# First message stage: sums of messages and gathered rows written plainly, in place of an accumulating scatter

**Profile.** One profiled execution on the slowest core, in us unless ns is written; L12 is line 12 of the kernel. 1 busy time (PEld: TensorE's weight loads), 2 busy tenths in 40 slices (PEclk: granted clock), 3 DMA queues, 4 the chain that ended last, 5 costly groups with the idle time before them and its releaser, 6 DMA issues. The chain is left out here.

```text
span 1878.7 us, 30284 instructions
## 1 busy us (share of the span) xinstructions
PE 1473.5 (78%) x7270; PEld 1244.9 (66%) x7270; DVE 1078.2 (57%) x3349; ACT 729.7 (39%) x2014; POOL 1420.4 (76%) x1338
## 2 busy tenths in 40 slices
PE   1938697788777788728888785898979889899794
PEld 1837687777776677625565564787767767777672
DVE  4445575555555555327777774666665665665662
ACT  1524354334334333314555553434333333333331
POOL 1657788888888888866666663588888888888887
PEclk9999798878888878859999998556565555555656
DMA  7999944444444444535555555355556556555555
GB/s 195 296 305 328 310 72 73 73 75 75 73 75 73 73 75 73 68 82 169 162 163 165 166 164 169 95 101 120 114 112 121 112 114 119 112 116 120 110 97 59
DMA packets 148702, 243.05 MB, mean 129 GB/s; under 512 B 21616, under 2 KB 125939, under 8 KB 146608
## 3 DMA queue, kind: packets, MB, share of 16 engines
q0 software_dynamic: 84672, 128.51, 37.8%
q1 hardware_dynamic: 63988, 114.06, 19.0%
HBM read 161.51 MB, written 133.78 MB: 157 GB/s over the span
## 5 line engine op out<-in xcount | busy, mean ns | idle before, releaser
L565 DVE BATCH_NORM_STATS2 layer_parts<-layer_rows 128x6 f32<-128x256 f32 x392 | 137.5, 413 | 476.7 <-DMA layer_rows<-x,layer_src_slot 258.5
L673 POOL DMA_INDIRECT nodes<-layer_msg,layer_dst_slot x196 | 329.1, 1679 | 47.1 <-issue 33.0
L1063 POOL DMA_INDIRECT nodes<-layer_result,layer_out_slot x196 | 318.0, 1622 | 47.7 <-issue 31.7
L754 PEld LDWEIGHTS psum<-layer_sel,layer_prod 128*128 128x128 f32 x1568 | 238.1, 221 | 107.5 <-issue 59.9
L754 PE MATMUL psum<-layer_sel,layer_prod 128*128 128x128 f32 x1568 | 246.9, 309 | 78.4 <-DVE layer_prod L737 78.3
L556 POOL DMA_INDIRECT layer_rows<-nodes,layer_dst_slot x196 | 244.7, 1249 | 73.2 <-issue 58.1
L556 POOL DMA_INDIRECT layer_rows<-x,layer_src_slot x196 | 221.7, 1131 | 82.3 <-issue 60.3
L556 POOL DMA_INDIRECT project_rows<-nodes,project_src_slot x196 | 198.8, 1014 | 86.8 <-issue 63.1
L923 PE MATMUL psum<-w_c_sb,project_turned 128*128 128x264 f32 x784 | 216.8, 400 | 52.5 <-ACT project_turned L956 38.2
L1188 PEld LDWEIGHTS psum<-w_dst_sb,layer_turned 128*128 128x128 f32 x784 | 199.3, 312 | 39.5 <-issue 3.7
L1200 PE MATMUL psum<-layer_weighted,layer_sel 128*128 128x264 f32 x392 | 224.8, 673 | 0.0
(11 more groups left out here) (141 smaller groups left out, 2369.2 us busy)
## 6 DMA issues: line engine op xcount, KB each, us to landing
nodes<-x SPq DMA_DIRECT2D x125, 400.0 KB
wh_rows<-project_wh SPq DMA_DIRECT2D x49, 528.0 KB
layer_wh<-wh_rows SPq DMA_DIRECT2D x49, 528.0 KB
layer_rows<-x,layer_src_slot POOLq DMA_INDIRECT x196
nodes<-layer_msg,layer_dst_slot POOLq DMA_INDIRECT x196
project_rows<-nodes,project_src_slot POOLq DMA_INDIRECT x196
layer_rows<-nodes,layer_dst_slot POOLq DMA_INDIRECT x196
nodes<-layer_result,layer_out_slot POOLq DMA_INDIRECT x196
```

The costliest lines, as they stand in the source:

```text
L565: last = dve.bn_stats(ln.parts[:, slot, u], ln.rows[:, slot, u])
L673: pool.indirect_dma_start(io.nodes, bass.IndirectOffsetOnAxis(ap=dst_slot[:, slot, u:u + 1], axis=0), msg[:, slot, u], None, bounds_check= ...
L754: last = pe.matmul(acc[u % 2][:, c * P:(c + 1) * P], prod[:, q, u, c * P:(c + 1) * P], sel[:, q, 0, u], start=(c == 0), stop=True, skip_gr ...
L1063: pool.indirect_dma_start(io.nodes, bass.IndirectOffsetOnAxis(ap=out_slot[:, slot, u:u + 1], axis=0), result[:, slot, u], None, bounds_che ...
```

**Timings so far.**

| | us |
|---|---|
| median of 3 runs | 1846.32 |
| lowest, highest | 1834.97, 1846.94 |
| span of the profiled execution | 1878.7 |
| DVE busy over the span | 1078.2 (57%) |
| PE busy over the span | 1473.5 (78%) |
| POOL busy over the span | 1420.4 (76%) |
| ACT busy over the span | 729.7 (39%) |

**Computes.**

```python
h = jnp.maximum(_layernorm(x, axis=-1), 0.0)
x = x + _L0_gnn_ref(h, ...)      # gather h[src], message per edge, segment_sum over dst
h = jnp.maximum(_layernorm(x, axis=-1), 0.0)
x = x + _L1_gnn_ref(h, ...)      # attention over the edges of each target, segment_sum over dst
return x
# in _L0_gnn_ref:
src = node_in[edge_src]
messages = msg_ang * msg_rad
agg = jax.ops.segment_sum(messages, edge_dst, num_segments=node_in.shape[0])
return agg / np.float32(np.sqrt(NUM_NEIGHBORS))
```

**Change tried.**

`layer0` gathers a second set of rows from x, those that the tile's sums will be written to (`targets`). VectorE adds `msg` and `targets` into a new tile `moved`, a group at a time, and the scatter writes `moved` to `nodes` with no accumulation. The index column LAST_ROW now holds, for an edge that isn't a run's last, the number of rows of the output in place of a spare row; it lies over the bound, and the bounds check drops that row in the gather as in the scatter. `targets` is set to zero once at the stage's start. The copies of x to `nodes` and the scatter's wait for them stay.

```diff
+SKIP = float(OUT_ROWS)
@@ prepare, VectorE
-            chain(dve.tensor_tensor(work[:], own[:], dummy[:], ALU.subtract))
-            chain(dve.tensor_tensor(work[:], work[:], is_last[:], ALU.mult))
-            chain(dve.tensor_tensor(cols[:, LAST_ROW], work[:], dummy[:], ALU.add))
+            chain(dve.scalar_tensor_tensor(work[:], own[:], -SKIP, is_last[:], ALU.add, ALU.mult))
+            chain(dve.tensor_scalar(cols[:, LAST_ROW], work[:], SKIP, None, ALU.add))
@@ layer0
+        target_slot = sb("target_slot", [P, D, G], I32)
+        targets = sb("targets", [P, D, G, FEAT])
+        moved = sb("moved", [P, D, G, FEAT])
...
@@ layer0, GpSimd
-            out_bound = pool.to_reg(OUT_ROWS - 1)
...
             def copy_targets(g, slot, n):
+                wait_apart(pool, ticks, targets_in[slot], n * 16 * G)
+                pool.tensor_copy(target_slot[:, slot], sh.index[LAST_ROW][:, tiles_of(g)]).then_inc(target_copied, 1)
+
+            def copy_outs(g, slot, n):
                 wait_apart(pool, ticks, scattered[slot], n * 16 * G)
                 pool.tensor_copy(needed_slot[:, slot:slot + 1], sh.copies_needed[:, bass.ds(g, 1)])
                 pool.tensor_copy(dst_slot[:, slot], sh.index[LAST_ROW][:, tiles_of(g)]).then_inc(dst_copied, 1)
+            def gather_target(slot, u):
+                pool.indirect_dma_start(targets[:, slot, u], None, io.x,
+                                        bass.IndirectOffsetOnAxis(ap=target_slot[:, slot, u:u + 1], axis=0),
+                                        bounds_check=ln.bound, oob_is_err=False).then_inc(targets_in[slot], 16)
             def scatter(slot, u):
                 pool.indirect_dma_start(io.nodes, bass.IndirectOffsetOnAxis(ap=dst_slot[:, slot, u:u + 1], axis=0),
-                                        msg[:, slot, u], None, bounds_check=out_bound,
-                                        compute_op=ALU.add).then_inc(scattered[slot], 16)
+                                        moved[:, slot, u], None, bounds_check=ln.bound,
+                                        oob_is_err=False).then_inc(scattered[slot], 16)
...
+                if there(g + 2):
+                    wait_apart(pool, ticks, moved_ready, g - 1)
+                    wait_apart(pool, ticks, target_copied, g + 3)
                 if there(g - 3):
                     wait_apart(pool, ticks, dst_copied, g - 2)
-                    wait_apart(pool, ticks, msg_out, (g - 2) * G)
+                    wait_apart(pool, ticks, moved_ready, g - 2)
...
                 for u in range(G):
                     if there(g + 3):
                         gather_rows(pool, ln, io.x, src_slot[:, near], near, (u,))
+                    if there(g + 2):
+                        gather_target(next_one, u)
                     if u == 1 and there(g + 4):
                         copy_sources(g + 4, slot)
+                    if u == 1 and there(g + 3):
+                        copy_targets(g + 3, *after(slot, n, D, 3))
                     if u == 2 and there(g - 2):
-                        copy_targets(g - 2, *after(slot, n - 1, D, 2))
+                        copy_outs(g - 2, *after(slot, n - 1, D, 2))
                     if there(g - 3):
                         scatter(back, u)
+            pool.memset(targets[:], 0.0).then_inc(targets_cleared, 1)
...
@@ layer0, VectorE
+            def move(g, slot, n):
+                dve.wait_ge(msg_out, (g + 1) * G)
+                dve.wait_ge(targets_in[slot], n * 16 * G + 16 * G)
+                wait_past(dve, scattered[slot], n * 16 * G)
+                dve.tensor_tensor(moved[:, slot], msg[:, slot], targets[:, slot], ALU.add).then_inc(moved_ready, 1)
             def group(g, slot, n):
                 if there(g + 1):
                     statistics(dve, ln, g + 1, *after(slot, n, D), by_act=True)
                 products(g, slot, slot % 2)
+                if there(g - 1):
+                    move(g - 1, *after(slot, n - 1, D, D - 1))
@@ layer0, ScalarE
-                        wait_past(act, scattered[slot], n * 16 * G)
+                        wait_past(act, moved_ready, g - D + 1)
```

More of the change, by code:

```diff
@@ L639, in layer0 @@
         dst_copied = sem("dst_copied")
+        target_copied = sem("target_copied")
+        targets_in = [sem(f"targets_in{s}") for s in range(D)]
+        targets_cleared = sem("targets_cleared")
+        moved_ready = sem("moved_ready")
         scattered = [sem(f"scattered{s}") for s in range(D)]
@@ L670, in copy_targets @@
                 pool.tensor_copy(dst_slot[:, slot], sh.index[LAST_ROW][:, tiles_of(g)]).then_inc(dst_copied, 1)
+            def gather_target(slot, u):
+                pool.indirect_dma_start(targets[:, slot, u], None, io.x,
+                                        bass.IndirectOffsetOnAxis(ap=target_slot[:, slot, u:u + 1], axis=0),
+                                        bounds_check=ln.bound, oob_is_err=False).then_inc(targets_in[slot], 16)
             def scatter(slot, u):
                 pool.indirect_dma_start(io.nodes, bass.IndirectOffsetOnAxis(ap=dst_slot[:, slot, u:u + 1], axis=0),
-                                        msg[:, slot, u], None, bounds_check=out_bound,
-                                        compute_op=ALU.add).then_inc(scattered[slot], 16)
+                                        moved[:, slot, u], None, bounds_check=ln.bound,
+                                        oob_is_err=False).then_inc(scattered[slot], 16)
             def group(g, slot, n):
-                near, back = (slot + 3) % D, (slot + 1) % D
+                near, next_one, back = (slot + 3) % D, (slot + 2) % D, (slot + 1) % D
                 if there(g + 3):
@@ L701, in _ @@
             for g in range(3):
+                copy_targets(g, g, 0)
+            for g in range(3):
                 wait_apart(pool, ticks, src_copied, g + 1)
                 gather_rows(pool, ln, io.x, src_slot[:, g], g)
+            wait_apart(pool, ticks, targets_cleared, 1)
+            for g in range(2):
+                wait_apart(pool, ticks, target_copied, g + 1)
+                for u in range(G):
+                    gather_target(g, u)
             for_groups(pool, D, group)
@@ L742, in group @@
                 products(g, slot, slot % 2)
+                if there(g - 1):
+                    move(g - 1, *after(slot, n - 1, D, D - 1))
             statistics(dve, ln, 0, 0, 0, by_act=True)
             for_groups(dve, D, group)
+            move(NG - 1, (NG - 1) % D, (NG - 1) // D)
         @block.tensor
```

**Outcome.** The kernel now needs 8.4% more time.

| | us |
|---|---|
| before, median of 4 runs | 1840.70 |
| after, median of 4 runs | 1996.05 (1991.32 to 1999.44) |
| ratio, 95% interval | 1.084 (1.079 to 1.088) |
| span of the profiled execution after | 1996.3 |

What follows compares the result with a forecast made beforehand. GpSimd was taken to bound the kernel: 5.8 us more a group less 1.6 us for plain scatters, some 4.2 us, about 205 us over 49 groups. It predicted 2050 us, between 1965 and 2145 us.

Steps and rivals of the forecast that it cites:

- GpSimd bounds the stage: First stage, 300 to 500 us: GpSimd busy 169.3 of 200 us, idle only for issue; a group of four tiles takes 14.46 us.
- A third transfer adds 5.8 us to a group: Target gather in every tile: 4 x 1.38 = 5.5 us a group, about 5.8 us with its index copy and wait.
- The plain scatter gives back 1.6 us a group: Scatter without accumulation: 2.2 us a group back if the gap to gathers is accumulation, nothing if direction; about 1.6 us taken.
- VectorE's addition stays off the path: VectorE's new addition reads four tiles at once; with over 5 us to spare in a group, it adds no time.
- The DMA traffic saved buys nothing: The read saved in the accumulating transfers gains no time, since the DMA engines are 46% busy there.
- The way to no slowdown: Dropped rows shorten two of three transfers to 0.75 us: group near 15 us, kernel about 1865 us; within 1% 0.04, faster 0.03.

**Why the prediction was right, and where a term was too small.**

The prediction was 2050 us, between 1965 and 2145 us, with 0.93 on slower; measured were 1996 us. Its mechanism held; one term of its sum was too small, and others were off by less.

- **GpSimd bounds the stage.** This held. The target gather put into the old kernel, its rows read by nobody, lengthened the kernel by 262 us, and the plain write in place of the accumulating one shortened it by 106 us, where GpSimd's own rows in this stage, busy and idle together, came to 260 us more and 112 us less. Even with plain writes and no gather, where TensorE was busy 87.7 of 100 us and GpSimd 82.2 us, groups followed each other at 12.04 us, the length of GpSimd's chain of transfers and of the issue time before them.
- **A third transfer adds 5.8 us to a group.** Nearly: the gather took 262.5 us over 49 groups with its issue, 5.4 us a group, and its index copy 0.2 us, together 5.6 us.
- **The plain scatter gives back 1.6 us a group.** This is the term that missed most. The prediction allowed for the whole gap between scatter and gather, 2.2 us, or nothing, and took a value between without a run that could tell the two apart. Removing the accumulation alone brought the scatter from 1679 to 1114 ns, and 4 x 0.565 = 2.3 us a group: the gap is all the accumulation, none of it the direction of the transfer. A group grew by 3.1 us (from 14.46 to 17.57 us) in place of 4.2 us, and 49 groups by 152 us. Of the 205 us forecast for 49 groups, this term takes off 32 us and the one before it 11 us; the index copies that were there before and the source gathers became 14 us shorter, which the prediction did not count, and the clearing of the target tile added 3.5 us. That leaves the 151 us of GpSimd's rows.
- **VectorE's addition stays off the path.** Of GpSimd's transfers one waited for it, for 0.3 us, and without it the kernel took 1984.8 us. But it wasn't free: with it GpSimd's transfers took 11.6 us more in all, a cost that the prediction did not name.
- **The DMA traffic saved buys nothing.** This held: the DMA engines fell from 46% to 25% busy in a kernel that got slower. What fell was packets: with the accumulation taken out alone, the profile counts the same 161.51 MB read from DRAM and the same 128.51 MB in GpSimd's DMA queue, in 65,856 packets in place of 84,672.
- **The way to no slowdown, GpSimd's time following the rows really moved.** It did not come about. With three rows in ten dropped in the accumulating scatter and nothing else changed, the transfer took 1693 ns against 1679 ns and the kernel 1837 us against 1842 us; a target gather with no row dropped took 1043 ns against 1035 ns.

The main cause of the outcome is that the change trades 0.57 us for 1.34 us of the engine that sets the pace. It takes 0.57 us of accumulation from each of 196 scatters (111 us of GpSimd's time with the idle time before them) and adds to each tile a gather of 1.04 us with 0.30 us of issue before it (262.5 us). The two halves taken one at a time measured -106 us and +262 us, together +156 us against +155 us measured for the whole. Part of that agreement is chance: both halves in one kernel, without the addition, made +142.5 us. Part of the 14 us between lies in the target gathers, which took 1096 ns on average in the kernel with the accumulating scatter and 1042 ns in the one with the plain one, 10.6 us over 196. Which VectorE instruction is running when a transfer begins is one difference between them, and no run singled it out.

The Trainium skill, "DMA: Bandwidth & Descriptors", section "Anatomy of one DMA — SWDGE (gpsimd) path", calls descriptor generation "small, variable" and puts most of a DMA's fixed 2 us in the write receipt. In this stage the landings overlap: a scatter of the changed kernel lands 2.4 us after its issue (median), and GpSimd begins its next transfer 1.3 us after the one before. What sets the pace is the 1.0 to 1.6 us that GpSimd itself is busy with each indirect transfer of 128 rows. No run here shows how much of that is the generation of descriptors; if it is most of it, it isn't small in this kernel, and the measurement decides.

**What to carry to other kernels.**

Where GpSimd issues indirect transfers end to end, price a change by the number of transfers and their kind, not by bytes: here each costs 1.3 us with its issue, and an accumulating one 1.9 us, whatever rows are dropped, as long as no VectorE instruction with two inputs is running when it begins. An accumulation is worth replacing when the plain write needs no further transfer (0.57 us saved each, 106 us here), and not when the old values must be gathered for it. Moving an addition to an engine with time to spare, and halving the share of the DMA engines, brought nothing while GpSimd set the pace.

**What the runs showed of the hardware.**

**Packets and dropped rows.** All DMA packets from 300 to 700 us, first for the kernel before, then for the one with the dropped rows alone, then for the one with plain writes alone:

```profile
DMA packets 21645, 29.51 MB, mean 74 GB/s; under 512 B 3597, under 2 KB 18061, under 8 KB 21645
```

```profile
DMA packets 21658, 26.18 MB, mean 65 GB/s; under 512 B 6912, under 2 KB 18064, under 8 KB 21658
```

```profile
DMA packets 12726, 34.82 MB, mean 87 GB/s; under 512 B 4240, under 2 KB 4240, under 8 KB 12720
```

With 121 gathers and 144 scatters, the last makes 12720 / 265 = 48 packets to a plain transfer: 4240 / 265 = 16 small ones and 32 of 4 KB, four rows each. GpSimd's DMA queue over the whole execution, packets and MB, for the kernel before and for the one with plain writes alone:

```profile
q0 software_dynamic: 84672, 128.51, 37.8%
q0 software_dynamic: 65856, 128.51, 32.0%
```

The 196 scatters made the difference, (84672 - 65856) / 196 = 96 packets each. So an accumulating scatter makes 48 + 96 = 144 packets: 16 small ones and 128 of one row. Dropping rows took the bytes in the stretch from 29.51 to 26.18 MB and left the packets where they were (21,645 and 21,658): a dropped row still makes a packet, a small one, as those under 512 B rose from 3597 to 6912. GpSimd's time and the packets go together in this: both are alike with and without the dropped rows, and both are smaller without the accumulation. Whether it is the writing of more descriptors that costs the 0.57 us was not tried.

**A transfer that begins while VectorE runs an instruction with two inputs takes longer.** Rows of GpSimd's timeline in the changed kernel, and of VectorE's beside them:

```profile
506.98 1.78 POOL L543 DMA_INDIRECT layer_rows<-x,layer_src_slot  x1 [0.31 <-issue]
509.06 1.00 POOL L670 DMA_INDIRECT layer_targets<-x,layer_target_slot  x1 [0.30 <-issue]
516.01 1.17 POOL L543 DMA_INDIRECT layer_rows<-x,layer_src_slot  x1 [0.31 <-issue]
```

```profile
506.91 0.95 DVE L749 TENSOR_TENSOR layer_prod<-layer_rows,layer_scaled 128x768 f32<-128x768 f32 x1
507.78 1.18 DVE L751 TENSOR_TENSOR layer_prod<-layer_rows,layer_scaled 128x768 f32<-128x768 f32 x1
508.88 0.94 DVE L754 TENSOR_REDUCE layer_prod<-layer_by_part 128x256 f32<-128x768 f32 x1
515.04 1.23 DVE L760 TENSOR_TENSOR layer_moved<-layer_msg,layer_targets 128x1024 f32<-128x1024 f32 x1 [5.21 <-ACT layer_msg L830]
```

The gather at 506.98 us began 0.07 us after a product of two inputs, which had 0.88 us left to run, and took 1.78 us, 0.76 us more than the 1.02 us of an undisturbed one. It ran on beside the next product, and that added nothing. The target gather at 509.06 us began beside the reduction of one input and took 1.00 us, as it does with nothing beside it. The gather at 516.01 us began with 0.26 us of the addition left and took 1.17 us. Another addition shows both sides, with the scatter that it began beside and the gather that began beside it:

```profile
392.20 1.02 POOL L675 DMA_INDIRECT nodes<-layer_moved,layer_dst_slot  x1 [0.16 <-POOL layer_dst_slot L667]
392.98 1.23 DVE L760 TENSOR_TENSOR layer_moved<-layer_msg,layer_targets 128x1024 f32<-128x1024 f32 x1 [5.41 <-ACT layer_msg L830]
393.53 1.60 POOL L543 DMA_INDIRECT layer_rows<-x,layer_src_slot  x1 [0.31 <-issue]
```

The scatter had begun before the addition and kept its 1.02 us; the gather began with 0.68 us of it left and took 1.60 us. This holds over the whole stage. 42 transfers began while an addition was running, and nearly all of those with over 0.1 us of it left took longer, by the time it had left less some 0.12 us; 46 transfers were under way when an addition began, and none took over 1.04 us. So it is not the running beside that costs, but the beginning. The 42 grew by some 9 us in all, of the 11.6 us that GpSimd's transfers gained with the addition; the rest is not accounted for one by one.

The Trainium skill, "SBUF — State Buffer", section "Who interferes with whom", says that a VectorE instruction with two inputs in SBUF contends with a GpSimd instruction that reads SBUF, while a reduction does not. The trace agrees in which instructions do it. The same section infers that such a `tensor_tensor` leaves the generation of a DMA's descriptors alone; here GpSimd's part of the transfer grew by up to 0.96 us, and the measurement decides.
